# Graph layers with dilated adjacency: the first stage with two quads in work, planned engine orders and shorter ranks

**Trace summary.** How to read it: one execution, slowest core, us unless ns; L and a number is a source line. 1 busy time by engine, 2 the same in 40 slices (tenths; PEclk the granted TensorE clock), 3 DMA queues, 4 the chain that set the end, 5 groups by cost and what they waited for, 6 DMA issues and landing times. The chain is left out here.

```text
span 3016.8 us, 41011 instructions
## 1 busy us (share of the span) xinstructions
PE 2784.0 (92%) x13446; PEld 1740.0 (58%) x13446; DVE 2277.1 (75%) x6124; ACT 1251.4 (41%) x3652; POOL 1082.2 (36%) x493
## 2 busy tenths in 40 slices
PE   6988999998999998899998997799999979999997
PEld 4655656655555655556655564455555545555786
DVE  4788998888988898898888886766566524676567
ACT  2544541545541554541554530233332224443564
POOL 4534333434333232321000000776666612443661
PEclk9999999999999999999999998899999989999998
DMA  6446336446327345326214102355554516996653
GB/s 215 134 136 206 105 99 213 137 130 210 109 84 227 113 133 192 105 62 190 91 57 164 60 15 98 128 212 215 191 188 181 189 70 242 396 395 270 241 200 126
DMA packets 304077, 492.27 MB, mean 163 GB/s; under 512 B 18544, under 2 KB 196080, under 8 KB 303856
## 3 DMA queue, kind: packets, MB, share of 16 engines
q1 hardware_dynamic: 303856, 489.57, 46.8%
HBM read 422.38 MB, written 67.11 MB: 162 GB/s over the span
## 5 line engine op out<-in xcount | busy, mean ns | idle before, releaser
L478 POOL TENSOR_SCALAR a_AT<-a_ats 128x512 uint8<-128x512 f32 x256 | 504.2, 1974 | 871.2 <-DMA a_ats<-in_adjT 809.3
L538 PE MATMUL a_acc<-a_ew,a_Hr 128*128 128x512 f32 x1536 | 796.0, 600 | 3.1 <-ACT a_hT L626 3.1
L717 DVE TENSOR_TENSOR a_ew<-adj,a_cos 128x512 f32<-128x512 f32 x768 | 522.6, 681 | 146.4 <-PE a_cos L531 145.2
L529 PE MATMUL a_cos<-a_nh 128*128 128x512 f32 x768 | 447.3, 582 | 2.4 <-DVE a_nl L709 2.4
L1286 POOL TENSOR_TENSOR b_dsum<-adj 128x1024 f32<-128x1024 f32 x16 | 141.9, 8870 | 662.2 <-DVE adj L1240 662.2
L538 PEld LDWEIGHTS a_acc<-a_ew,a_Hr 128*128 128x128 f32 x1536 | 292.3, 191 | 73.3 <-DVE a_ew L717 3.6
L640 ACT ACTIVATE a_vr<-a_D,a_sm_b,a_sm_sc 128x128 f16<-128x128 f32 x560 | 210.6, 456 | 246.0 <-DVE a_sm_b L766 245.4
L531 PE MATMUL a_cos<-a_nh,a_nl 128*128 128x512 f32 x768 | 306.3, 399 | 0.0
L530 PE MATMUL a_cos<-a_nl,a_nh 128*128 128x512 f32 x768 | 305.9, 398 | 0.0
L1130 PE MATMUL b_acc<-adj,b_h 128*128 128x512 f32 x512 | 224.3, 596 | 22.5 <-DVE adj L1240 22.5
L1290 POOL TENSOR_TENSOR b_dsum<-b_dsum,adj 128x1024 f32<-128x1024 f32 x96 | 225.8, 2352 | 14.1 <-POOL b_dsum L1290 0.5
(11 more groups left out here) (204 smaller groups left out, 4756.6 us busy)
## 6 DMA issues: line engine op xcount, KB each, us to landing
adj<-in_adjT SPq DMA_DIRECT2D x108, 1024.0 KB, 12.7
adj<-in_adjT SPq DMA_DIRECT2D x128, 512.0 KB, 5.8
a_ats<-in_adjT SPq DMA_DIRECT2D x256, 256.0 KB, 3.4
a_af<-in_adj SPq DMA_DIRECT2D x256, 256.0 KB, 3.4
scr_keep<-a_kp SPq DMA_DIRECT2D x128, 128.0 KB, 1.8
b_kp<-scr_keep SPq DMA_DIRECT2D x16, 1024.0 KB, 8.2
c_zi<-scr_z SPq DMA_DIRECT2D x32, 512.0 KB, 6.1
c_ai<-scr_ag SPq DMA_DIRECT2D x32, 512.0 KB, 7.0
```

Source lines behind the costliest of these rows:

```text
L478: e.tensor_scalar(AT[i][:, 4 * h:4 * h + 4, blk(k)].bitcast(U8), ats[h][:], 0.0, ONE8, ALU.is_gt, ALU.mult).then_inc(T["at"], 1)
L529: e.matmul(cos[j][:], n[:, blk(k)], n[:, half(j)], start=True, stop=False)
L538: e.matmul(acc[j][:], Hr[u % 2][:, k, :], ew[idx % 3][:], start=(k == 0), stop=(k == NK - 1)).then_inc(E["agg"], 1)
L717: e.tensor_tensor(ew[idx % 3][:], adj[g % 2][:, k, half(j)], cos[j][:], ALU.mult).then_inc(E["ew"], 1)
```

**Old kernel.**

| what | value |
|---|---|
| median of 3 runs | 3014.82 us |
| profiled execution | 3018.62 us, span 3016.8 us |
| whole span: busy TensorE, VectorE, ScalarE, GpSimd | 2784.0, 2277.1, 1251.4, 1082.2 us |
| 0 to 1850 us: TensorE busy | 1707.2 us, the sum over its windows |
| 1800 to 1850 us: TensorE busy | 49.27 us |
| 1850 to 1900 us: TensorE busy | 21.97 us, granted clock 0.73 |
| 50 to 1850 us: granted clock | 0.98 to 1.00 in each window |

**Computes.**

```python
# layer 0: three convolutions for each graph
h = relu(layernorm(x))
for W, b in layers:
    h = h @ W + b
    nh = h / maximum(norm(h), 1e-12)
    cos = einsum('bij,bkj->bik', nh, nh)
    h = einsum('bpq,bqc->bpc', adj * cos, h)      # relu but for the last one
x = x + h

# dilation: row after row; a removal in an early row is seen by the later ones
def step(carry, n):
    row = carry[n]
    num = sum(row)
    sf = where(num > 10, (num + 1) // 2, 1)
    rank = cumsum(row)
    rm = row & (rank % sf == 0) & (mask[n] != 0) & (num > 1)
    carry[n] = row & ~rm
    carry[:, n] = carry[:, n] & ~rm
adj_d = adj * dilated(adj > 0)
# layer 1: three sage layers on adj_d with batch norm, then a linear layer
```

**Change tried.**

- Two quads are in work at once (0 with 1, then 2 with 3), each with tiles of its own for the small values.
- The removals of a block's rows are stored in the tile of the transposed adjacency, in the columns of that block (`TT`), in place of a tile `R`. The masks are made as soon as their blocks are there.
- Each engine has an order of its own, which a planner makes from costs of the steps, ranks of urgency and a pace (`Planner.order`).
- A wide rank sums pairs of blocks with 256 columns; the suffix counts come from six extra columns of `base` and go in through four biases. `rule` puts the reciprocal of the step into the scale, so that `drop` and `wide` compare with 1.0 and a `drop` takes all four graphs in one instruction. The crosses and the checks also take four graphs each.
- Two cosines follow each other, then two aggregations; there are four `ew` buffers in place of three. The squares are planned in four parts.

```diff
+PAIRS = True
+EW = 4
+PACE = 18.6
+AHEAD = 26
+GAP = 0.2
+FIRST = 10
...
+    def order(self, rings):
...
+        for _ in range(len(steps)):
+            best = None
+            for e in ENGINES:
+                for ready, s in waiting[e]:
+                    t = start(ready, s)
+                    if t is None:
+                        continue
+                    rank = s.rank - (t - ready) / AGING
+                    if best is None or (t, ENGINES.index(e), rank, ready) < best[:4]:
+                        best = (t, ENGINES.index(e), rank, ready, s)
...
+        add("pe", ("cos", idx), 740, 3, ([("dve", "ho", u)] if idx % 16 == 0 else []) +
+            ([("dve", "cos", idx - 2)] if idx > 1 else []), "pe")
+        add("dve", ("cos", idx), 600, 0, [("pe", "cos", idx)] +
...
+        add("pe", ("agg", idx), 858, 3, [("dve", "cos", idx)] +
...
+    for idx in range(0, total, 2):
+        for n in (idx + 2, idx + 3):
+            if n < total:
+                cos(n)
+            if not PAIRS:
+                agg(n - 2)
+        if PAIRS:
+            agg(idx)
+            agg(idx + 1)
...
+    for n in sorted(range(QUADS * NK), key=lambda n: (n // NK // 2 * NK + n % NK, n // NK % 2)):
+        quad, k = divmod(n, NK)
+        p, K, prev = quad % 2, ROUNDS[k], block_before(n)
+        place = (quad // 2 * (NK + GAP) + k + 0.5 * p) / PACE
+        begin = max(0, int(FIRST + (total - FIRST) * place))
+        gate = [("pe", "agg", begin)] if n else []
...
+        for r in range(K):
+            add("pe", ("rank", n, r), 260, 1, [("dve", "drop", n, r - 1)] if r else ready, None, "D0")
+            add("dve", ("rule", n, r), 1290, 3, [("pe", "rank", n, r)] + ([] if r else [("dve", "base", n)] + done))
+            add("act", ("rank", n, r), 1830, 1, [("dve", "rule", n, r)], None, None, "D0")
+            add("dve", ("drop", n, r), 610, 3, [("act", "rank", n, r)] + ([] if r else [("dve", "cross", n)]))
+        add("dve", ("bias", n), 700, 3, [("dve", "rule", n, K - 1)])
+        add("dve", ("check", n), 610, 6, [("dve", "drop", n, K - 1)])
+        for i in range(Q):
             for j in range(2):
...
+                add("pe", ("wide", n, i, j), 330, 1, [("dve", "drop", n, K - 1)], None, "D1")
+                add("act", ("wide", n, i, j), 1140, 1, [("pe", "wide", n, i, j), ("dve", "bias", n)], None, "v", "D1")
+                add("dve", ("wide", n, i, j), 605, 4, [("act", "wide", n, i, j)], None, None, "v")
...
+    return P.order({"D0": 1, "D1": 1, "ats0": 1, "ats1": 1, "af": 3, "v": 3, "kp": 3})
...
                     for q in range(4 * j, 4 * j + 4):
-                        t = e.matmul(Dp[:, j, q * 128 - j * 512:512],
-                                     Sd[i][K % 2][:] if q == k else AT[i][:, q, blk(k)],
-                                     C["UL"][:, 0:512 - (q * 128 - j * 512)], start=(q == 4 * j),
-                                     stop=(q == 4 * j + 3), skip_group_check=True)
+                        b, odd = q - 4 * j, q % 2
+                        t = e.matmul(D1[:, b:b + 2 - odd, :],
+                                     Sd[p][K % 2][:, i, :] if q == k else TT[:, Q * p + i, q, blk(k)],
+                                     C["UL"][:, 0:128 if odd else 256], start=(b == 0), stop=(b == 3),
+                                     skip_group_check=True)
...
+                    for g in range(2):
+                        t = e.activation(v[c % 3][:, g * 256:g * 256 + 256], D1[:, 2 * g:2 * g + 2, :].rearrange(
+                            "p b c -> p (b c)"), ACT.Abs, bias=wb[p][:, i, 2 * j + g:2 * j + g + 1],
+                            scale=sm[p]["sc"][:, i:i + 1])
...
-                    for i in range(Q):
-                        e.wait_ge(T["vr"], Q * rr + i + 1)
-                        e.scalar_tensor_tensor(Sd[i][(r + 1) % 2][:], vr[:, i, :], sm["sf"][:, i:i + 1], X[i][:],
-                                               ALU.is_equal, ALU.is_lt, saturate=False).then_inc(T["sd"], 1)
+                    e.wait_ge(T["vr"], Q * nth["act", "rank", n, r])
+                    e.scalar_tensor_tensor(Sd[p][(r + 1) % 2][:], vr[p][:], 1.0, X[p][:], ALU.is_equal, ALU.is_lt,
+                                           saturate=False).then_inc(T["sd"], 1)
...
+                    e.scalar_tensor_tensor(TT[:, slot, 4 * j:4 * j + 4, blk(k)],
+                                           v[c % 3][:].rearrange("p (q c) -> p q c", c=128), 1.0,
+                                           Ab[:, slot, half(j)].rearrange("p (q c) -> p q c", c=128),
+                                           ALU.not_equal, ALU.is_lt, saturate=False).then_inc(T["rw"], 1)
```

More of the change, by code:

```diff
@@ L177, in dve @@
             e.tensor_scalar(C["mv"][:], C["mf"][:], 0.0, None, ALU.not_equal)
-            e.memset(C["two1"][:, 1:2], 1.0)
-            e.memset(C["zero1"][:, 1:2], 1.0)
+            e.memset(C["steps"][:, 1, :, 0], 2.0)
+            e.memset(C["steps"][:, :, :, 1], 1.0)
+            for g in range(1, 4):
+                e.memset(C["steps"][:, :, 0:2 * g, 2 + g], 2.0)
             e.wait_ge(S["ident"], 1)
@@ L210, in col8 @@
     return t[:, g * NK:g * NK + NK]
[L213 to L230, removed]
-            for i in range(Q):
[L232 to L236, removed]
-            for i in range(Q):
[L238 to L277, removed]
-            for j in range(2):
[L279 to L288, removed]
@@ L291, in layer0_plan @@
-def layer0_plan():
[L292 to L351, removed]
@@ L354, in round_of, with __init__, add, transfer @@
[L354 to L363, removed]
+class Step:
+    def __init__(self, engine, name, cost, rank, after, takes, frees):
+        self.engine, self.name, self.cost, self.rank = engine, name, cost, rank
+        self.after, self.takes, self.frees, self.end = after, takes, frees, None
+class Planner:
+    def __init__(self):
+        self.steps, self.chains = {}, {}
+    def add(self, engine, name, cost, rank, after=(), chain=None, takes=None, frees=None):
+        after = list(after)
+        if chain:
+            if chain in self.chains:
+                after.append(self.chains[chain])
+            self.chains[chain] = (engine,) + name
+        self.steps[(engine,) + name] = Step(engine, name, cost, rank, after, takes, frees)
+    def transfer(self, name, cost, after=(), chain=None, takes=None, frees=None, rank=3):
+        self.add("sp", name, 70, rank, after, chain, takes)
+        self.add("dma", name, cost, 0, [("sp",) + name], None, None, frees)
+    def order(self, rings):
+        steps = self.steps
+        todo = {key: len(s.after) for key, s in steps.items()}
+        users = {key: [] for key in steps}
+        for key, s in steps.items():
+            for a in s.after:
+                users[a].append(key)
+        taken, held = {r: 0 for r in rings}, {}
+        free = {r: [0] * n for r, n in rings.items()}
+        clock, waiting, out = ({e: z() for e in ENGINES} for z in (int, list, list))
+        def offer(s):
+            ready = max((steps[a].end + (SIGNAL if a[0] != s.engine else -TAIL[a[0]]) for a in s.after), default=0)
+            waiting[s.engine].append((ready, s))
+        def start(ready, s):
+            t = max(ready, clock[s.engine])
+            if s.takes:
+                at = free[s.takes][taken[s.takes] % len(free[s.takes])]
+                t = None if at is None else max(t, at + SIGNAL)
+            return t
+        for s in steps.values():
+            if not s.after:
+                offer(s)
+        for _ in range(len(steps)):
[8 more added lines that the diff above has]
+                        best = (t, ENGINES.index(e), rank, ready, s)
+            t, s = best[0], best[4]
+            e = s.engine
+            waiting[e] = [w for w in waiting[e] if w[1] is not s]
+            if s.takes:
+                slot = taken[s.takes] % len(free[s.takes])
+                taken[s.takes] += 1
+                free[s.takes][slot] = None
+                held[(s.takes,) + s.name] = slot
+            clock[e] = t + s.cost
+            s.begin, s.end = t, clock[e] + TAIL[e]
+            out[e].append(s.name)
+            if s.frees:
+                free[s.frees][held[(s.frees,) + s.name]] = s.end
+            for key in users[(e,) + s.name]:
+                todo[key] -= 1
+                if todo[key] == 0:
+                    offer(steps[key])
+        return out
@@ L374, in layer0 @@
         xt = P.sb("x", [128, NK, 128])
-        hT = [P.sb(f"hT{i}", [128, N]) for i in range(2)]
+        hT = P.sb("hT", [128, N])
         Hr = [P.sb(f"Hr{i}", [128, NK, 128]) for i in range(2)]
@@ L379, in layer0 @@
         tmp = P.sb("tmp", [128, NK, 128])
-        ew = [P.sb(f"ew{i}", [128, 512]) for i in range(3)]
+        ew = [P.sb(f"ew{i}", [128, 512]) for i in range(EW)]
         acc = [P.ps(f"acc{i}", [128, 512]) for i in range(2)]
@@ L404, in layer0 @@
-        Dp = P.ps("D", [128, 2, 512])
+        Ab = P.sb("Ab", [128, 2 * Q, N], FP8)
```

(147 more changed lines are left out.)

389 lines of the change are left out of this document (240 added, 149 removed).

**Predicted.** The prediction took TensorE to bound the first stage; 3015 less 54 (ranks), 15 (pairs) and 60 us (waits) gave 2886, and a few us for VectorE answering cosines sooner made 2880 us, range 2810 to 2950.

**Outcome.** Change in run time: -3.1%.

| | before | after |
|---|---|---|
| median | 3014.31 us (3007.82 to 3019.81, 4 runs) | 2922.08 us (2917.80 to 2925.22, 4 runs) |
| profiled execution | 3018.62 us | 2917.8 us |
| span | 3016.8 us | 2915.9 us |
| ratio after to before | | 0.9694, 95% interval 0.9671 to 0.9717 |

The kernel is faster by 92 us, 3.1%; 2880 us were predicted, with a range of 2810 to 2950 us. The two profiled executions lie 101 us apart, so figures from the traces add up to some 100 us and not to 92.

What follows compares the result with a forecast made beforehand.

Steps and rivals of the forecast that it cites:

- a faster VectorE: First stage: VectorE answering the cosines sooner takes a few us more off, from 2886 to 2880 us.
- TensorE bounds the stage: First stage, about 1.87 of 3.02 ms: TensorE is the bound, busy 188 us in a typical 200, VectorE 173.
- The shorter ranks: Wide ranks, half a row: 768 columns in place of 1280 remove 54 us from TensorE over 128 times.
- Pairs of cosines: First stage: cosines in pairs halve changes between two kinds of matmul, 10 to 20 us, 15 in the sum.
- Two quads fill the waits of the rounds: Dilation: two quads and a cost-based order remove half to two thirds of TensorE's 109 us idle, 60 us.
- VectorE gets 115 us lighter by joined removals: Dilation rounds: four removals of 371 ns become one of 650 ns, saving VectorE about 115 us over 140 rounds.
- The danger named: First stage: wrong fixed orders cost TensorE 1 us in each of 140 rounds, about 3070 us; chance of slower 0.11.

**Why the prediction was right, and where it was wrong.**

The prediction forecast a gain of 135 us and a time of 2880 us; the gain was 92 us and the time 2922 us, in the range but 42 us above the likeliest case. Its sum was 54 us for shorter wide ranks, 15 us for cosines in pairs, 60 us of waits and a few us for a faster VectorE.

**The main cause.** The first stage became shorter above all because TensorE has less to do, and also waits less: its busy time in the stage fell from 1721 to 1646 us and its idle time from 148 to 124 us. With the wide ranks put back to 1280 columns and the removals to four instructions, on a kernel that also had quads in sequence and alternating cosines, the time went from 2923.6 to 2975.6 us: 52 us of the 92 are these two. The other 40 us, from 2975.6 to the 3016 us of the kernel before, belong to what that kernel still had of the change. One part of them can be seen: the four ranks of a round follow each other after one joined wait, and the repeated ranks kept TensorE busy for 43.6 us in that kernel and for 75.4 us before the change. The planned orders, the joined crosses and checks and the early masks make up the rest; they were not tried one by one. The new steps need an order that fits them: in one common list, whose widths nobody tuned for them, they took 3273.5 us.

**TensorE bounds the stage: right.** Longer ranks alone cost 34 us (2955.9 us). It is not the only bound: four removals, which change only VectorE's work, cost 14 us (2936.0 us).

**The shorter ranks, put at 54 us: right as work of TensorE, too large as time.** In two kernels that differ only in the ranks and the removals, with quads in sequence and alternating cosines, the wide ranks keep TensorE busy for 183.5 us at 1280 columns and for 129.6 us at 768, which is 54 us. Put back alone in the changed kernel they cost 34 us. The end of the stage hides nothing of it, since the stretch from the last aggregation to the last mask is 28.7 us with either. By an estimate from the clock's records 12 of the 20 us are the clock, which was at half for 86 us of the stage in place of 119 us; the rest stays open.

**Pairs of cosines, put at 15 us: wrong.** Alternating cosines alone gave 2901.8 us, 20 us less; alternating and with quads in sequence 2923.6 us, the same as the change. No saving can be seen, neither in the time nor in TensorE's work, which is 1605 us with pairs and 1607 us without, by an estimate that sets busy time at half the clock to half.

**Two quads fill the waits of the rounds, put at 60 us: the term that failed most.** TensorE's idle time in the stage fell by 24 us. Ahead of the matmuls of the dilation, where the prediction had added up 109 us, it fell to 63 us. Two quads are not the reason: with the quads one after the other it stayed away, 3.8 us ahead of the repeated ranks against 41.0 us before the change, and the kernel took 2897.9 us. The order of the steps is the likely one: in one list the same group has 145.7 us. The old steps were not run in a planned order, so this is not shown by itself. Against these 47 us stand 24 us more of waiting at the start of the units, for the last step of their preparation, which the plan lets come late while VectorE serves the dilation. The prediction had no term for new waits.

**The end of the stage had no term either.** The dilation ended after the units, with 27 us of masks alone, one each 1.53 us, in which TensorE idled for 17 us. With the pace, which sets how early the dilation's blocks may begin, at 20.0 in place of 18.6 that tail went, TensorE's idle time in the stage was 108 us in place of 124, and the kernel took 2897.6 us, 24 us less. How much of this is the tail and how much another plan is not known: two edits that each seemed to gain 24 and 20 us came to nothing together, so a new plan alone can move the time by some 20 us.

**In TensorE's work three misses nearly cancel, which is luck.** The prediction had 69 us for ranks and pairs, and TensorE's busy time fell by 75 us. But pairs gave none of their 15 us. The joined wait of a round's ranks gave some 30 us that no term stood for, 75.4 to 43.5 us of busy time. And the clock, for which there was no term either, took back 16 us by the same estimate: TensorE was at half its clock for 119 us of the stage, where it had been for 52 us.

**VectorE gets 115 us lighter by joined removals: too large a credit to joining.** The removals' busy time fell from 194.0 to 97.6 us. Four separate ones that compare with a constant and wait once take 130.3 us, so joining saves 33 us, and the constant and the single wait 64 us; with the bias steps and the rest VectorE's busy time fell by 80 us. The Trainium skill, VectorE: DVE Perf Modes, section "The TRN2 errata — SBUF-src ops pay a fixed extra latency per instruction", says that one large tile pays the fixed latency once and many small ones pay it each time. The trace agrees in direction: 697 ns for one instruction of 512 elements a partition, 294 ns for each of four with 128.

**The danger named, that in-order engines wait when an order is wrong on the chip: it did not come with the change,** but the kernel with one list shows that it is real: 257 us more idle time on TensorE. The time of 3070 us that the prediction gave for it does not follow from its own terms: 140 rounds with 1 us more each make 3020 us from 2880 us, and 3086 us if the 60 us of waits stay too.

**What to carry to other kernels.**

When steps are joined so that an engine has fewer and longer instructions, the order of every in-order engine has to be made anew with them: here the same steps took 2922 us in planned orders and 3274 us in one common list that was not tuned for them. Judge the parts of such a change only against several plans, since most edits remake the whole order: two edits that each seemed to gain 20 us gained nothing together, and one constant of the pace gave 24 us. Compare the granted clock of the plans before the steps are credited: 15 of those 20-odd us were busy time at a higher clock. Look at the end of the stage; if one of two interleaved jobs runs there alone, try another pace.

**What the runs showed of the hardware.**

A compare of 128 elements a partition took 371 ns with a scalar read from a column of the tile and 294 ns with a constant in the instruction, operation, shapes and types being the same; the shortest of each took 334 and 274 ns. The first kind also waited for each graph by itself, so the constant is the likely cause and was not tried alone. Moving a factor into the scale that ScalarE applies anyway, together with one wait for four graphs, took 64 us from VectorE's busy time, about twice the 33 us of joining four instructions.

TensorE's clock was lower though the engine was busier on the whole: 0.97 in the first stage against 0.99. It did not fall more often, 13 times against 15, but stayed down for longer, 119 us against 52 us. The last 27 us of these are the end of the stage with its masks: there TensorE was busy for 9.66 of 25 us, and the mean clock was 0.53. Windows of the changed kernel around another fall:

```profile
1555.00:1562.00 7.00, 6.64 (x31) 3.59 (x29) 6.90 (x19) 5.46 (x17) 0.00 (x0) 1.00 0.11 40
1562.00:1569.00 7.00, 2.31 (x41) 1.71 (x41) 6.59 (x15) 2.73 (x10) 0.00 (x0) 0.72 0.22 66
1569.00:1576.30 7.30, 5.83 (x23) 4.64 (x24) 5.53 (x16) 4.24 (x9) 0.00 (x0) 0.50 0.00 1
1576.30:1589.90 13.60, 13.60 (x61) 8.10 (x60) 10.81 (x34) 8.61 (x20) 0.00 (x0) 0.91 0.01 2
```

At the start of a unit TensorE had only steps of the dilation to do and was busy for 2.31 of 7 us; the clock then stood at 0.50, which is 1.2 GHz, over the next 7.3 us, in which it was busy for 5.83 us. The clock's other level in these rows is 1.00, 2.4 GHz. A cosine's matmul of 512 columns was followed by the next after 0.43 us at the lower level and after 0.23 us at the higher. The Trainium skill, TensorE: Matmul & The Clock Gate, section "Part 1: The HAM clock gate (the "warmup" mystery)", says that the throttled state is the default and that activity releases it; the trace agrees on the second point, as the clock is at 0.91 over the last 13.6 us shown, in which TensorE was busy throughout. The 16 us named among the misses are an estimate of what the clock cost here; no run changed the clock alone.
